# Expert results scattered with addition into the output, instead of into a buffer that is summed at the end

**Profile.** One profiled execution on the slowest core, in us unless ns is written; L12 is line 12 of the kernel. 1 busy time (PEld: TensorE's weight loads), 2 busy tenths in 40 slices (PEclk: granted clock), 3 DMA queues, 4 the chain that ended last, 5 costly groups with the idle time before them and its releaser, 6 DMA issues.

```text
span 564.2 us, 11851 instructions
## 1 busy us (share of the span) xinstructions
PE 482.6 (86%) x3310; PEld 285.2 (51%) x3310; DVE 372.4 (66%) x1318; ACT 327.3 (58%) x661; POOL 372.7 (66%) x719
## 2 busy tenths in 40 slices
PE   2579999998998998998998998779799999999910
PEld 1234444443443444434443443358688888888800
DVE  4488877889889889899889899642455212222225
ACT  2227786776676676685775766566355555655500
POOL 7646585586987887887886876745767744454520
PEclk9979999999999999999999999799899999999975
DMA  2223234133234223224224202158866966665049
GB/s 61 66 68 103 67 91 123 55 91 122 74 88 131 75 81 117 88 85 116 83 68 117 90 26 78 62 174 245 284 183 194 317 205 205 187 200 163 23 127 319
DMA packets 56022, 71.30 MB, mean 126 GB/s; under 512 B 11278, under 2 KB 42738, under 8 KB 55958
## 3 DMA queue, kind: packets, MB, share of 16 engines
q1 hardware_dynamic: 51414, 62.02, 36.7%
q0 software_dynamic: 4544, 8.54, 4.4%
HBM read 36.96 MB, written 21.40 MB: 103 GB/s over the span
## 4 chain that ended last, share of the span: by engine, by line
PE 52%; DVE 18%; issue 9%; POOL 9%; SPq 5%; DMA 4%; ACT 1%; POOLq 0%; DVEq 0%; ACTq 0%
PE slots L711 11%; PE acc_bank L720 11%; PE slots L620 7%; PE acc_bank L652 6%; PE slots L637 5%; DVE masked L892 3%; SPq L471 3%; PE misc L590 3%; POOL z_dram L1165 3%; DVE row_max L886 3%; DVE z L848 2%; POOL probs L1182 2%; PE slots L616 2%; DMA y_in<-y_dram 2%; POOL y_dram L1212 1%
## 5 line engine op out<-in xcount | busy, mean ns | idle before, releaser
L770 ACT ACTIVATE probs<-slots 128x512 f32<-128x512 f32 (+1 forms) x352 | 185.5, 562 | 89.0 <-PE slots L637 86.1
L892 DVE CUSTOM_DVE_ANT_0 masked<-slots,causal_row 128x512 bf16<-128x512 f32 (+1 forms) x256 | 148.7, 614 | 20.3 <-PE slots L620 20.2
L620 PE MATMUL slots<-stack_k,stack_q 125*128 125x256 bf16 (+3 forms) x512 | 128.8, 308 | 20.1 <-DVE row_max L892 8.8
L1182 POOL TENSOR_SCALAR_AFFINE_SELECT probs<-probs 128x128 f32<-128x128 f32 (+2 forms) x352 | 116.5, 352 | 43.1 <-ACT probs L770 39.4
L637 PE MATMUL slots<-stack_q,stack_k 128*128 128x256 bf16 (+3 forms) x512 | 126.0, 301 | 4.3 <-DMA stack_q<-max_rows 3.0
L1212 POOL DMA_INDIRECT y_dram<-y,z_in x78 | 76.4, 979 | 67.0 <-DVE y L1061 51.0
L800 ACT ACTIVATE hidden<-slots,w_in 128x256 f32<-128x256 f32 x156 | 66.5, 474 | 70.5 <-PE slots L711 70.5
L652 PE MATMUL acc_bank<-probs,v 128*32 128x512 f32 (+3 forms) x1024 | 95.9, 448 | 2.3 <-POOL probs L1182 1.8
L620 PEld LDWEIGHTS slots<-stack_k,stack_q 125*128 125x128 bf16 x512 | 48.3, 100 | 96.3 <-DVE row_max L892 50.6
L1165 POOL DMA_INDIRECT z_dram<-z,pos x64 | 63.4, 990 | 31.1 <-DVE pos L988 16.7
L711 PE MATMUL slots<-hdnT,w_in 128*128 128x256 f32 x312 | 74.7, 383 | 2.6 <-ACT hdnT L793 1.9
(11 more groups left out here) (153 smaller groups left out, 522.1 us busy)
## 6 DMA issues: line engine op xcount, KB each, us to landing
w_in<-in_wpack SPq DMA_DIRECT2D x39, 516.0 KB, 3.6
o_dram<-oT SPq DMA_DIRECT2D x32, 256.0 KB, 2.2
stack_q<-parts SPq DMA_DIRECT2D x96, 64.0 KB
stack_k<-parts SPq DMA_DIRECT2D x96, 64.0 KB
z_in<-z_dram SPq DMA_DIRECT2D x39, 132.0 KB, 2.7
y_in<-y_dram SPq DMA_DIRECT2D x8, 512.0 KB, 7.3
xt<-in_x SPq DMA_DIRECT2D x8, 256.0 KB, 3.8
onT<-o_dram SPq DMA_DIRECT2D x8, 256.0 KB
```

What stands on the lines that cost most here:

```text
L620: mm = pe.matmul(cols[:, i, :], q[0:K1, hh, blk * P:blk * P + P], k[0:K1, hh, 0:w], start=len(heads) == 1, stop=True, skip_group_check=True)
L770: act.activation(probs_of(n), columns(n, slot), ACT.Exp, scale=SCALE).then_inc(s_exp, 1)
L892: dve.tensor_tensor_reduce(out=masked[:, n % MASKED, 0:w], in0=slots[:, slot, 0:w], in1=causal_row[:, T - w:T], scale=1.0, scalar=NEG, op0 ...
L1182: pool.affine_select(out=diag, in_=diag, compare_op=ALU.is_ge, fill=0.0, base=0, pattern=[[0, len(heads)], [1, P]], channel_multiplier=-1) ...
```

**Old kernel.**

- time, median of 3 runs (lowest to highest): 569.14 us (566.47 to 569.22)
- profiled execution: its time, its span: 566.37 us, 564.2 us
- TensorE (PE) busy: 482.6 us, 86%
- GpSimd (POOL) busy: 372.7 us, 66%
- VectorE (DVE) busy: 372.4 us, 66%
- ScalarE (ACT) busy: 327.3 us, 58%
- mean granted clock of TensorE: 0.966 of full speed
- scatters of results to `y_dram` (line 1212): 78, 979 ns each on GpSimd

**Task.**

```python
x = x + attention(layernorm(x), W_qkv, b_qkv, W_proj, b_proj)   # 16 heads, causal softmax
xf = layernorm(x).reshape(-1, 128)
top_vals, top_idx = top_k(xf @ Wg, 2)
comb = one_hot(top_idx) weighted by softmax(top_vals), times alpha
for e in range(8):
    hdn = layernorm(xf) * ln_w[e] + ln_b[e]
    a = gelu(hdn @ fc1_w[e] + fc1_b[e], approximate=True)       # 128 -> 512
    out = out + (a @ fc2_w[e] + fc2_b[e]) * comb[:, e:e + 1]    # 512 -> 128
return x + out
```

**Change tried.** The residual rows of a batch (`xt`, after the projection) are stored to `out` within the schedule. The scatters of the expert results go to `out` itself, with an addition in the DMA; the row's number is now that of the token, and the two results of a token have the same destination. GpSimd starts the scatters of a tile when those of the tile before have landed, and ahead of the first tile and of tile 17 it also waits for the stores of the residual rows. `y_dram`, its loads and the sums are gone. The eight dispatches of batches 6 and 7, which stood at one place each of the schedule, stand three and two places apart (a tile has three places).

```diff
+OUT = 72
...
+            at(n + OUT, "out", g // NG)
...
-                "r_copy": 0, "r_comb": 1, "rank": 1, "dispatch": 4},
+                "r_copy": 0, "r_comb": 1, "rank": 1, "dispatch": 4, "out": 3},
...
-                "dispatch": 27}}
+                "dispatch": 27, "out": 18}}
+    LATE_STEP = {6: 3, 7: 2}
...
+        if s[0] == "dispatch":
+            place += LATE_STEP[s[1]] * s[2]
...
-    add(*(("y_load", b) for b in range(B)), *(("out", b) for b in range(B)))
...
-            def load_y(b):
-                for i in range(TILES - Y_RING, TILES):
-                    wait_added(sp, i)
-                sp.dma_start(y_in[:, b, :, :], y_dram[2 * T * b:2 * T * b + 2 * T, :]
-                             .rearrange("(n p j) c -> p n (j c)", p=P, j=2)).then_inc(s_yin[b], 16)
-
             def store_out(b):
-                wait(sp, s_sum, b + 1)
+
+                wait(sp, s_free, misc_no[("proj", b)] + 1)
                 sp.dma_start(out[b].rearrange("(n p) c -> p n c", p=P), xt[:, NT * b:NT * b + NT, :])\
-                  .then_inc(s_out, 16)
+                  .then_inc(s_out if b < EARLY_BATCHES else s_out_late, 16)
...
-            sp.wait_ge(s_out, 16 * B)
+            for i in range(TILES - Y_RING, TILES):
+                wait_added(sp, i)
+            sp.wait_ge(s_out, 16 * EARLY_BATCHES)
+            sp.wait_ge(s_out_late, 16 * (B - EARLY_BATCHES))
...
-            def sum_y(b):
-                dve.wait_ge(s_yin[b], 16)
-                link(dve.tensor_tensor(pair[:, b % 2, :, :], y_in[:, b, :, 0:C], y_in[:, b, :, C:2 * C], ALU.add))
-                tile = xt[:, NT * b:NT * b + NT, :]
-                dve.tensor_tensor(tile, pair[:, b % 2, :, :], tile, ALU.add).then_inc(s_sum, 1)
...
             def turn_y(i):
                 wait(pool, s_ys, i + 1)
+                if i == 0:
+                    pool.wait_ge(s_out, 16 * EARLY_BATCHES)
+                if i == EARLY:
+                    pool.wait_ge(s_out_late, 16 * (B - EARLY_BATCHES))
+                if i > 0:
+                    wait_added(pool, i - 1)
                 for n in range(TILE // P):
-                    pool.indirect_dma_start(out=y_dram[:, :],
+                    pool.indirect_dma_start(out=out.rearrange("b t c -> (b t) c"),
                                             out_offset=bass.IndirectOffsetOnAxis(
                                                 ap=z_in[:, i % Z_RING, n, ID:ID + 1].bitcast(U32), axis=0),
-                                            in_=y[:, i % Y_RING, n, :], in_offset=None, bounds_check=2 * B * T - 1, oob_is_err=False)\
+                                            in_=y[:, i % Y_RING, n, :], in_offset=None, bounds_check=B * T - 1, oob_is_err=False,
+                                            compute_op=ALU.add)\
                         .then_inc(s_add[i % Y_RING], 16)
```

More of the change, by code:

```diff
@@ L301, in build @@
         z_dram = nc.dram_tensor("z_dram", [E * REGION + TILE, ROW], F32, kind="Internal").ap()
-        y_dram = nc.dram_tensor("y_dram", [2 * B * T + TILE, C], F32, kind="Internal").ap()
         with ExitStack() as attention:
@@ L334, in build @@
         y = sb("y", [P, Y_RING, TILE // P, C])
-        y_in = sb("y_in", [P, B, NT, 2 * C])
-        pair = sb("pair", [P, 2, NT, C])
         s_x = [sem(f"s_x{b}") for b in range(B)]
@@ L373, in build @@
         s_disp = [sem(f"s_disp{j}") for j in range(2)]
-        s_yin = [sem(f"s_yin{b}") for b in range(B)]
-        s_sum = sem("s_sum")
         s_zin = [sem(f"s_zin{j}") for j in range(Z_RING)]
@@ L380, in build @@
         s_add = [sem(f"s_add{j}") for j in range(Y_RING)]
-        s_out = sem("s_out")
+        s_out, s_out_late = sem("s_out"), sem("s_out_late")
         def wait(eng, semaphore, value):
@@ L563, in _ @@
                   "o_load": load_o, "o_invert": store_inverse, "o_spread": spread_inverse, "init_rows": init_rows, "pad_rows": pad_rows,
-                  "load": load_tile, "y_load": load_y, "out": store_out})
-            sp.wait_ge(s_out, 16 * B)
+                  "load": load_tile, "out": store_out})
+            for i in range(TILES - Y_RING, TILES):
+                wait_added(sp, i)
+            sp.wait_ge(s_out, 16 * EARLY_BATCHES)
+            sp.wait_ge(s_out_late, 16 * (B - EARLY_BATCHES))
         @block.tensor
@@ L1063, in turn_y @@
                    .then_inc(s_ys, 1)
-            def sum_y(b):
-                dve.wait_ge(s_yin[b], 16)
-                link(dve.tensor_tensor(pair[:, b % 2, :, :], y_in[:, b, :, 0:C], y_in[:, b, :, C:2 * C], ALU.add))
-                tile = xt[:, NT * b:NT * b + NT, :]
-                dve.tensor_tensor(tile, pair[:, b % 2, :, :], tile, ALU.add).then_inc(s_sum, 1)
-            walk({"y_load": sum_y, "ln_stats": ln_stats, "ln_agg": aggregate, "ln_apply": ln_apply, "split": split, "bias": bias,
+            walk({"ln_stats": ln_stats, "ln_agg": aggregate, "ln_apply": ln_apply, "split": split, "bias": bias,
                   "pass1": pass1, "maxT": turn_max, "o_invert": invert, "o_scale": scale_o, "proj": project_out,
@@ L1138, in init_experts @@
                 link(pool.tensor_copy(expert_ids[:, :, :].rearrange("p n e -> p (n e)"), ids_i[:, :]))
-                link(pool.iota(token_ids[:, :, :], pattern=[[1, 2], [2 * P, B * NT]], base=0, channel_multiplier=2))
+                link(pool.iota(token_ids[:, :, :], pattern=[[0, 2], [P, B * NT]], base=0, channel_multiplier=1))
                 link(pool.iota(steps_i[:, :], pattern=[[TILE, CAP // TILE]], base=0, channel_multiplier=0))
@@ L1156, in init_blank @@
                 link(pool.memset(z[:, :, :, :, GATE + 1:ROW].rearrange("p b j n w -> p (b j n) w"), 0.0))
-                pool.iota(blank[:, :, ID].bitcast(I32), pattern=[[1, TILE // P]], base=2 * B * T,
+                pool.iota(blank[:, :, ID].bitcast(I32), pattern=[[1, TILE // P]], base=B * T,
                           channel_multiplier=TILE // P).then_inc(s_blank, 1)
```

**Estimate beforehand.** TensorE bounded the expert part at 3.9 us a tile; the wait makes links of 5.2 us. 385 + 203 = 588 us of span, some 5 us to run time, 593, and 8 us for the addition: 602 us, range 566 to 645.

**Outcome.** The kernel now needs 13.5% more time.

The changed kernel takes 645.63 us (median of 10 runs, 642.01 to 647.54) against 569.06 us for the kernel before in the same series: a ratio of 1.1346, 95% interval 1.1308 to 1.1383. It is 76.6 us slower. The profiled execution took 645.2 us, with a span of 643.5 us.

The account below looks back on a forecast made before the run.

Parts of the forecast that it names:

- the removed end: After the last scatter landed at about 542.9 us, loading back, sums and last store until 564.2: 21.3 us off the path.
- strongest way to the other side: Scatters landing near 2.10 us make a link 3.9 us, TensorE stays the bound: 548 us; faster by over 0.5%: 0.14.
- The 548 us: Time if TensorE stays the bound and only the end is removed: 569 - 21 us.
- the price of the addition: At each scatter's destination, a row must be read before it is written: 0.2 us a link allowed, 8 us in all.
- 593 us: Whole run with the wait, before any allowance for the addition: span of 588 us plus some 5 us.
- The link of 5.2 us: GpSimd's step from tile to tile with the wait: 0.5 us waking and issuing, 1.27 between scatters, 3.4 landing.
- The 5 us between a run's time and its span: Whole run: time stands some 5 us above the profiled span (569.14 against 564.2), added to the forecast span.
- Between the two scatters of a tile 1.27 us: On GpSimd, the link's time from a tile's first scatter to its second (529.22 to 530.50).
- Waking and issuing 0.5 us: On GpSimd, estimated time per link to wake and issue, above the 0.30 us idle between a tile's two scatters.
- Landing 3.4 us: At the end of each link, the second scatter's landing, priced at the median of 3.4 us.
- the spreading of the dispatches off the path: Late dispatches on GpSimd: spreading them was said to lie off the path, with no cost or gain counted.
- 588: Span forecast without the addition: first scatter at 385.0 us plus thirty-nine links, 203 us; 24 more than before.

**Why the prediction was right in direction and wrong in size.**

**The main cause.** The changed kernel is 76.6 us slower because GpSimd starts a tile's scatters only when those of the tile before have landed. Each of 39 tiles thus costs a whole round on GpSimd (a link: two issues, the landing of the second, and waking), 6.57 us on average (first scatters from 385.25 to 634.77 us, 38 links), where TensorE needs 3.9 us. With the addition kept and the wait taken away (every result into a place of its own, last sums left out) the kernel took 567.3 us instead of 645.6: the wait is worth 78 us there. With the wait kept and plain scatters in place of adding ones it took 593.8 us. With neither it took 552.75 us.

| | plain scatters | adding scatters |
|---|---|---|
| no wait for the tile before | 552.75 us | 567.3 us |
| with the wait | 593.8 us | 645.6 us |

The two kernels without the wait also scatter to a buffer of their own instead of to `out`; no run separates what the destination does. Alone, the wait costs 41 us and the addition 15 us; together they cost 93 us, since a slower scatter is paid in full once each link waits for it. The average link confirms it: 5.19 us with plain scatters, 6.57 with adding ones, and 38 times 1.38 is 52 us, the difference of the two measured times.

**Right: the direction and the mechanism.** The prediction held that hidden landings become a chain, longer per tile than TensorE's work, and that this outweighs the removed end. Both were measured. Its strongest way to the other side, landings so quick that a link is no longer than TensorE's 3.9 us, did not occur: even the quietest links took 4.2 us with plain and 5.4 us with adding scatters. The landing of 2.10 us that it went by was that of the last scatter, at a time when the DMA engines moved 5 GB/s (529 to 544 us): such a scatter moves next to no rows. The 548 us that it gave for that case lies close to the 552.75 us of the kernel with neither wait nor addition.

**Wrong: the price of the addition, 0.2 us a link and 8 us in all.** This is the step that failed. For the wait without the addition the prediction had 593 us, and with plain scatters and the wait the kernel took 593.78 us. The addition then cost 51.9 us (645.63 - 593.78), 1.38 us a link, where 8 us were allowed. Two quiet links, in which GpSimd does nothing else and no weights are loaded, show where it goes: 4.37 us plain (562.67 to 567.04 in that kernel) against 5.95 us adding (612.18 to 618.13 in the changed one, and the same from 564.33 to 570.28). Of the 1.58 us between them 1.16 are the issues on GpSimd, two of 1.55 us in place of two of 0.97; the remaining 0.4 us are a longer landing. The prediction had priced the addition only as a read at the destination, not as work of GpSimd.

**Right by luck: 593 us for the wait alone.** The forecast was 385 us, 39 plain links of 5.2 us, and 5 us from span to time. The link of 5.2 us agrees with the plain average of 5.19, but its terms do not agree with a plain link: a quiet one took 4.37 us, and the first 22 took 5.54 on average (387.01 to 508.80). The 5 us between a run's time and its span compared a median with the span of a faster run, which itself took 566.37 us, 2.2 above its span. And 593 and 8 are 601, not 602.

**Wrong in part: the terms of a link.** The forecast had 5.4 us times 39 in it; measured were 6.57 on average. Against the quiet link of the changed kernel, 5.95 us, the terms were:

- Between the two scatters of a tile 1.27 us, taken from plain scatters; measured 1.85, by the longer issue.
- Waking and issuing 0.5 us; measured 0.84.
- Landing 3.4 us, and 0.2 for the addition; measured 3.26 in that link. Here two mistakes cancel: 3.4 was the median landing of a plain scatter in the kernel before; with the wait a plain one takes 2.5 us in the median (2.25 in the quiet link above), an adding one 3.4.

That is 0.55 us a link, 21 us over 38 links.

**Wrong: that all links are alike.** Up to 540 us the links took 7.05 us on average, not 5.95, which is 24 us more over 22 links. In this stretch the 16 dispatches of the last two batches stand on the same engine, and the rows and weights of the late tiles are loaded. The timeline of GpSimd in the changed kernel shows links of about 8 us during those loads, with no dispatch between:

```profile
484.32 1.55 POOL L1209 DMA_INDIRECT out<-y,z_in  x1 [3.35 <-DMA out<-y,z_in]
486.17 1.55 POOL L1209 DMA_INDIRECT out<-y,z_in  x1 [0.30 <-issue]
492.21 1.55 POOL L1209 DMA_INDIRECT out<-y,z_in  x1 [4.49 <-DMA out<-y,z_in]
494.06 1.55 POOL L1209 DMA_INDIRECT out<-y,z_in  x1 [0.30 <-issue]
500.28 1.55 POOL L1209 DMA_INDIRECT out<-y,z_in  x1 [4.67 <-DMA out<-y,z_in]
```

The idle time ahead of the first scatter of a tile is 4.5 us there against 2.6 in the quiet stretch, and its releaser is the landing. The DMA engines were 83% busy from 484 to 516 us against 42% from 540 to 596; that the loads lengthen the landings is argued from this, not tested. The prediction called the spreading of the dispatches off the path. With the chain on GpSimd the dispatches are on it, spread or not, and spreading them changed nothing: put back at one place, the kernel took 643.8 us.

Counted so, link by link, the two are 45 of the 47.5 us by which the span passed the forecast one (643.5 against 588 and 8 allowed); the rest lies at the end, behind the last link. It divides the same 47.5 us in another way and is not a cost on top of the addition's: plain links, too, were longer in the first stretch, which the forecast's plain link of 5.2 us happened to cover.

**The removed end.** The prediction priced it at 21.3 us, from the last landing to the end of the span. The kernel without wait and addition gained some 16 us: some microseconds from the start of the last scatter to the end remain in every version (6.9 us in the changed kernel, against 23.4 before).

**The need of the wait, and the landing.** The Trainium skill, page "DMA: Bandwidth & Descriptors", section "Rules for kernel authors", says that an accumulating DMA reads its destination first and writes it later, that another write which lands in between is lost, and that one must wait for the earlier DMA's semaphore. So some wait is needed between two tiles that hold the same token; no run here let two additions meet, so none shows a loss. A tile holds rows of one expert, and the two results of a token come from two experts, so two tiles of the same expert share no row of `out`: the change waits more often than this asks for. No run tried fewer waits. The same page of the Trainium skill, section "Anatomy of one DMA — SWDGE (gpsimd) path", gives about 2.0 us and the bytes over 436 GB/s for one DMA, by which a scatter of 64 KB is estimated at 2.15 us. Plain scatters on a quiet queue come near it (2.25 us where rows were moved, 2.10 where next to none were); adding ones landed after 3.26 us, and that formula has no term for them.

**What to carry to other kernels.**

Before an ordered wait is put between transfers that ran free, work out the whole round: issue, landing under the load of that stretch, and waking, and compare it with the bound of a tile; landings that cost nothing while nobody waits for them (4.4 us in the median with adding scatters and no wait, at 567.3 us) become the kernel's rate once somebody does. Price an operation with a new mode from a measurement of that mode, since both issue and landing can change, and multiply by the number of links. An engine that turns into the bound also puts on the path whatever else stands in its order.

**What the runs showed of the hardware that was not expected.**

The addition makes the issue of an indirect scatter of 128 rows of 512 bytes 60% longer on GpSimd, 1552 ns against 972, with and without the wait. The software queue then counts 13,280 packets in place of 4,544 for the same 8.54 MB, and its share of the DMA engines' time goes from 4.3% to 9.5% (plain and adding scatters, both with the wait).

A tile that hardly moves data keeps nearly the whole link. In the changed kernel the last tiles move next to nothing (the DMA engines run at 1 GB/s or less), and a link still takes 5.41 us (629.36 to 634.77), with a landing of 2.73 us; plain ones take 4.22 us (579.94 to 584.16) and 2.10 us. The two landings differ by 0.63 us, nearly the 0.58 us of the longer issue that they contain. In the quiet links with rows they differ by 1.01 us (3.26 against 2.25), so the rest of the adding scatter's longer landing shows only where rows are moved.
